# Turned adjacency made bytes by VectorE instead of ScalarE, its loads two halves a tile, x in four loads

## The chip, the cores and the metric

The kernel runs on the 8 cores of one Trainium2 chip, one batch element on each; every core gets the whole adjacency and all weights. The metric is device time in microseconds of the slowest core. Before the change it is 416.37 us, the median of three runs (416.08 to 417.02).

## The reference

Two graph layers over 2048 nodes with 256 features, each with a residual and a layer norm. The first scores all pairs of nodes through two weight matrices, the second has four heads with additive scores.

```python
# layer 0, per batch element
h1 = x @ W1; h2 = x @ W2; h3 = x @ W3
e = leaky_relu(h1 @ h2.T, 0.2)
e = where(adj > 0, e, -1e12)
x = layernorm(x + relu(softmax(e) @ h3))
# layer 1: 4 heads of 64
q = (x @ W).reshape(N, 4, 64)
e = leaky_relu(e_src[:, None] + e_dst[None, :], 0.2)     # q times the two halves of a
e = where(adj > 0, e, -9e15)
x = layernorm(x + elu(softmax(e) @ q))
```

## The kernel before

**Two stages.** `build_dense` is layer 0 and the matmul for q, in 16 tiles of 128 rows; `build_heads` is layer 1. Each engine has its own program, with its instructions in an order written out by hand; semaphores join them, and an engine that waits holds all that stands behind the waiting instruction.

**A tile of layer 0.** In loop step t, TensorE makes the scores of tile t + 1 in four banks (`make_e`, L399; a ring of three banks in PSUM, so the fourth bank needs VectorE's first mask of that tile), turns the high parts of the probabilities of tile t (`turn_p`, L432), multiplies them with h3 (`make_pv_high`, L446 and L447), turns the normalised rows of tile t - 1 (`turn_x1`, L465), makes q from them (`make_q`, L475), and ends with the low parts (`make_pv_low`, L454). In even steps it makes the next two tiles' y besides (`make_y`, L382). VectorE takes the reciprocal of the denominators (`invert`, L788), masks the four banks (`mask`, L753), makes residual, moments and the normalised rows (L795 to L816), the low part of the turned rows (L821), the mask values of tile t + 2 from the adjacency (`make_bias`, L732), in even steps the low part of y (`low_y`, L716), and splits the probabilities of tile t + 1 into high and low (L775, L782). ScalarE does the leaky relu, the exponentials (L575, L587) and the copies from PSUM (L595 for the turned probabilities, L603, L609, L614, L616, and L556 for y). GpSimd makes the reciprocal deviation (L319) and sums q (L348).

**The turned adjacency.** Layer 1 needs the adjacency turned, as bytes in SBUF: `adjT`, where an edge is the byte 0x40. It comes in 32 halves of 128 x 1024 int32, 512 KB each, through two buffers (`adjT_in`). ScalarE's `linked` (L563) makes a half into bytes by a relu with a huge scale, and VectorE's `turned_edges` (L738) then ANDs a whole tile of them to 0x40. Which step does which half is said by `links`: two halves a step (one between the first two copies of turned probabilities, one at the end of the step), and three in steps 5 to 8 (`THREE_LINKS`); all are done in step 13. The SP queue issues the load of half n + 2 where half n is done.

**The SP queue** also issues the loads of the adjacency rows (L240), the turning of the low parts of the probabilities as transposing transfers (`turn_low`, L266), x in one load of 2 MB ahead of the loop (L294), and the broadcast of the s rows in step 9 (L274, L278).

**The extended W.** W with eight columns for the score vectors and a scale; VectorE makes its columns early, `scale_w` stands at the end of step 0, ScalarE's `extended_w` (L622, L624) in step 1 behind the first `linked` there, and VectorE's `low_extended_w` (L851) in step 1.

**Towards the heads.** From step 10 on ScalarE makes the masks of head 0 for the first eight target tiles (`near_step`, L1234, listed in `NEAR_STEPS`), and VectorE cuts them by the edges (`near_cut`, L1330 and L1332, listed in `NEAR_CUTS`). The rest of the near steps and cuts stands at the end of the layer and at the start of the heads. There ScalarE makes the masks of the other half (`far_step`) and then whole ones, VectorE cuts them, and TensorE sums over them (L1153).

Of the kernel before, what the change touches and what calls it, by code (L numbers as in the profile page):

```python
# [19 lines left out]
P = 128  # L20
# [7 lines left out]
ALU = mybir.AluOpType  # L28
# [9 lines left out]
HUGE = 2.0 ** 100  # L38
# [9 lines left out]

NEAR_STEPS = {10: (0, 1), 11: (2, 3), 12: (4, 5), 13: (6, 7), 14: (8,), 15: (9, 10, 11, 12), 16: (13, 14)}
NEAR_CUTS = {11: (0,), 12: (1, 2), 13: (3, 4), 14: (5,)}  # L50

THREE_LINKS = (5, 6, 7, 8)
D_READY = {10: (0, 9), 12: (9, 11), 14: (11, 13), 16: (13, 15)}
# [6 lines left out]
def build_dense(nc, sems, st, s_first, edge_rows, xT, x, adj, adj_turned, w1T, w2T, W3, W, a):  # L60
# [16 lines left out]
    with ExitStack() as ctx:  # L77
# [6 lines left out]
        def sem(name):  # L84
            return sems.enter_context(nc.semaphore(name))
# [59 lines left out]
        xT_loaded = [sem(f"xT_loaded{b}") for b in range(NB)]  # L145
        x_loaded = sem("x_loaded")
        adj_full = [sem(f"adj_full{half}") for half in range(2)]
# [19 lines left out]
        linked_full = sem("linked_full")  # L167
        adjT_full = sem("adjT_full")
        e_made = sem("e_made")
# [49 lines left out]

        def links(t):  # L220

            n = 2 * t + sum(u < t for u in THREE_LINKS)
            if t in THREE_LINKS:
                return n, n + 1, n + 2
            return (n, None, n + 1) if n < 2 * NT else (None, None, None)

        def turned_with(t):

            ended = [n for n in links(t - 1) if n is not None]
            return [n // 2 for n in ended if n % 2 == 1]  # L230

        def makes_y(t):

            return (t + YT) // YT if t % YT == 0 and t + YT < NT else None

        def sync_program(sp):
# [17 lines left out]
            def load_turned_edges(n):  # L254
                j, half = divmod(n, 2)
                if n > 1:
                    sp.wait_ge(linked_full, n - 1)
                sp.dma_start(adjT_in[:, half], adj_turned[j * P:(j + 1) * P, half * EDGE_HALF:(half + 1) * EDGE_HALF]
                             ).then_inc(adjT_loaded[half], 16)
# [20 lines left out]

            def load_linked_after(n):

                if n is not None and n + 2 < 2 * NT:
                    load_turned_edges(n + 2)

            load_turned_edges(0)
            load_turned_edges(1)
            for half in range(2):
                load_edges(1, half)
            for half in range(2):  # L290
                load_edges(2, half)
            for half in range(2):
                turn_low(0, half)
            sp.dma_start(x_all[:], x.rearrange("(t p) c -> p t c", p=P)).then_inc(x_loaded, 16)  # L294
            for t in range(NT - 1):
                begin, middle, end = links(t)
                load_linked_after(begin)
                if t + 3 < NT:
                    load_edges(t + 3, 0)
                load_linked_after(middle)  # L300
                if t + 3 < NT:
                    load_edges(t + 3, 1)
                if t == S_PART_AT[0]:
                    spread_s(0)
                turn_low(t + 1, 0)
                load_linked_after(end)
                turn_low(t + 1, 1)
            spread_s(1)
            sp.wait_ge(edge_turned_full, 1)
# [237 lines left out]
        def scalar_program(act):  # L547
# [10 lines left out]

            def linked(n):

                j, half = divmod(n, 2)
                act.wait_ge(adjT_loaded[half], 16 * (j + 1))
                nc.scalar.activation(adjT[:, j, half * EDGE_HALF:(half + 1) * EDGE_HALF], adjT_in[:, half], ACT.Relu,  # L563
                                     scale=HUGE, saturate=False).then_inc(linked_full, 1)

            def high_h3(unit):
# [88 lines left out]
            for t in range(NT - 1):  # L655
                if t > 0:
                    relu(t - 1)
                high_pT(t, 0)
                begin, middle, end = links(t)
                if begin is not None:  # L660
                    linked(begin)
                high_pT(t, 1)
                if t == 1:
                    extended_w()
                leaky(t + 1, 0)
                if middle is not None:
                    linked(middle)
                if t in S_PART_AT:
                    copy_s_part(S_PART_AT.index(t))
                if t in NEAR_STEPS:  # L670
                    near_steps(t, 0)
                high_pT(t, 2)
                if t > 0:
                    high_x1T(t - 1)
                leaky(t + 1, 1)
                leaky_maximum(t + 1)
                high_pT(t, 3)
                exponentials(t + 1, 0)
                exponentials(t + 1, 1)
                if makes_y(t) is not None:  # L680
                    high_y(makes_y(t))
                if t > 0:
                    copy_q(t - 1)
                if end is not None:
                    linked(end)
                if t in NEAR_STEPS:
                    near_steps(t, 1)
# [13 lines left out]
            near_steps(NT - 1, 2)  # L701
            near_steps(NT - 1, 3)
            high_x1T(NT - 1)
            near_steps(NT, 0)
            copy_q(NT - 1)
            near_steps(NT, 1)

        def vector_program(dve):
# [25 lines left out]

            def turned_edges(j):

                dve.wait_ge(linked_full, 2 * j + 2)
                nc.vector.tensor_scalar(adjT_words[:, j, :], adjT_words[:, j, :], EDGE_BITS, None, ALU.bitwise_and  # L738
                                        ).then_inc(adjT_full, 1)

# [49 lines left out]
            def residual(t):  # L790
                s = t % 2
                dve.wait_ge(gat_full, t + 1)
                if t == 0:
                    dve.wait_ge(x_loaded, 16)
                nc.vector.tensor_tensor(gat[:], gat[:], x_all[:, t, :], ALU.add).then_inc(summed_full, 1)  # L795
# [94 lines left out]
            for t in range(NT - 1):  # L890
                if t > 0:
                    invert(t - 1)
                if t in D_READY:
                    st.ready_d(dve, *D_READY[t])
                mask(t + 1, 0)
                if t > 0:
                    for j in turned_with(t):
                        turned_edges(j)
                    residual(t - 1)
                    moments(t - 1)  # L900
# [13 lines left out]
                mask(t + 1, 3)  # L914
                row_maximum(t + 1)
                if t > 0:
                    low_x1T(t - 1)
# [7 lines left out]
                if makes_y(t) is not None:  # L925
                    low_y(makes_y(t))
                split_high(t + 1, 0)
                split_low(t + 1, 0)
# [3 lines left out]
                split_low(t + 1, 1)  # L932
                if t == 0:
                    scale_w()
            L = NT - 1
# [6 lines left out]
            st.near_cut(dve, 6)  # L942
            normalise(L - 1)
            st.near_cut(dve, 7)
            low_x1T(L - 1)
            st.near_cut(dve, 8)
            st.near_cut(dve, 9)
            invert(L)
# [4 lines left out]
            add_eps(L)  # L953
            st.near_cut(dve, 10)
            normalise(L)
            low_x1T(L)
            st.near_cut(dve, 11)
            st.near_cut(dve, 12)

# [5 lines left out]
        stage.pT_lo_full = pT_lo_full  # L965
        stage.pT_turned, stage.adjT_full, stage.q_summed = pT_turned, adjT_full, q_summed
        stage.edge_turned_full, stage.ones_made = edge_turned_full, ones_made
# [3 lines left out]
def build_heads(nc, sems, st, s_rows, out):  # L971
# [16 lines left out]
    with ExitStack() as ctx:  # L988
# [257 lines left out]
        def scalar_program(act):  # L1246
# [35 lines left out]
            nc.scalar.activation(s_turned_sb[:], acc[0:H * NT, 3, 0:P], ACT.Copy).then_inc(s_turned_full, 1)  # L1282
            near_step(act, NT - 1)
            first_high_part(1)
            first_high_part(2)
            for j in range(5):
                far_step(j)
# [46 lines left out]
        def near_cut(dve, j):  # L1334
            dve.wait_ge(st.adjT_full, j + 1)
            dve.wait_ge(near_step_full, j + 1)
            cut(0, j, near, near_mask_full)
# [9 lines left out]
        def vector_program(dve):  # L1347
# [108 lines left out]

            dve.wait_ge(st.sd_full, NT)
            nc.vector.tensor_reduce(d_top[:], sd[:, H:2 * H, :], AX.X, ALU.max).then_inc(d_top_part, 1)
            ready_d(dve, NT - 1, NT)
            for k in range(NT - SPREAD):  # L1460
# [6 lines left out]
                                    ).then_inc(top_diagonal_full, 1)  # L1467
            near_cut(dve, 13)
            dve.wait_ge(top_spread, 1)
# [12 lines left out]
            low_part(0, FIRST[2], 3)  # L1482
            for j in range(14, NT):
                near_cut(dve, j)
# [78 lines left out]
def two_graph_layers(nc, xT, x, adj, adj_turned, w1T, w2T, W3, W, a, out):  # L1563
# [8 lines left out]
    with ExitStack() as ctx:  # L1572
# [24 lines left out]
        st.pT_lo_full = dense.pT_lo_full  # L1597
        st.adjT_full, st.edge_turned_full, st.ones_made = dense.adjT_full, dense.edge_turned_full, dense.ones_made
        heads = build_heads(nc, ctx, st, s_rows, out)
# [53 lines left out]
```

## Time and profile before

| | |
|---|---|
| median of three runs | 416.37 us |
| profiled execution | 416.83 us |
| its span, longest core (core 6) | 415.0 us |
| shortest core (core 3) | 408.6 us |
| mean granted clock | 0.979 to 0.986 |
| TensorE busy | 375.3 us, 90% |
| VectorE busy | 331.0 us, 80% |
| ScalarE busy | 303.7 us, 73% |

The span goes from a core's first to its last instruction. Busy time of TensorE has modelled ends. A granted clock of 1.00 is the higher of its two levels, 2.4 GHz. In lists of waits the engine and line that stood still come first, then what ended the wait, the sum in us, the number of times and the longest. In the timeline the columns are the start and the length in us, the engine, the line, the operation, what it writes and reads, and in brackets the idle time ahead of it and what ended that.

### The profile page before, as it was taken

To read this page: it belongs to the slowest core of one execution; us is meant where nothing else is said; L and a number is where in the kernel's file an instruction comes from. 1 tells how busy PE (TensorE), PEld (TensorE's weight loads), DVE (VectorE), ACT (ScalarE), POOL (GpSimd) and SP (SyncE) were. 2 spreads that over 40 slices of the span, in tenths; PEclk is the share of its full clock that TensorE was granted. 3 is DMA by queue.
4 is the path that set the end of the run, shared out by engine and by line. 5 is a ranking of instruction groups with operands and counts; after the bars stand their busy time and mean duration, and the time that the engine had idled before them with its cause. 6 is when DMAs were issued, how large, how long until landed. Compare 5 with 4: busy or idle time off the path is not lost.

```text
span 414.9 us, 14225 instructions; the slowest of 8 cores (408.6 to 415.0 us)
## 1 busy us (share of the span) xinstructions
PE 375.3 (90%) x6189; PEld 308.6 (74%) x6189; DVE 331.0 (80%) x785; ACT 303.7 (73%) x381; POOL 36.4 (9%) x52
## 2 busy tenths in 40 slices
PE   8898949999998897899999998899997998999990
PEld 8755636777666565568766777798997998999990
DVE  2499658686883892996998976899997999988985
ACT  2537566688568557678887886699999999999143
POOL 0300000010110010110011111100000000000021
PEclk9999989999999999999999999899999999999997
DMA  7945999599676978979786214033100402000014
GB/s 196 259 162 160 241 278 211 150 218 215 192 165 186 263 157 201 219 204 245 203 203 184 46 28 109 3 107 87 73 5 22 137 5 55 6 3 5 5 66 141
DMA packets 51192, 56.16 MB, mean 135 GB/s; under 512 B 35437, under 2 KB 40762, under 8 KB 50746
## 3 DMA queue, kind: packets, MB, share of 16 engines
q1 hardware_dynamic: 50698, 53.66, 49.3%
q0 software_dynamic: 432, 1.60, 2.0%
q8 instruction: 48, 0.79, 0.7%
q14 instruction: 14, 0.11, 0.1%
HBM read 43.12 MB, written 2.14 MB: 109 GB/s over the span
## 4 chain that ended last, share of the span: by engine, by line
DVE 27%; ACT 25%; PE 20%; DMA 13%; issue 10%; SPq 2%; POOL 1%; POOLq 0%; DVEq 0%; ACTq 0%
ACT masks L1234 16%; DMA adjT_in<-adj_turned 9%; PE e_ps L399 7%; DVE masks L1330 4%; DVE masks L1332 4%; DVE probs L775 3%; DMA probs<-xT 3%; PE out_ps L446 2%; PE out_ps L447 2%; ACT probs L587 2%; PE out_ps L454 2%; DVE probs L753 2%; DVE values L1361 2%; ACT probs L575 2%; DVE probs L782 2%
## 5 line engine op out<-in xcount | busy, mean ns | idle before, releaser
L1153 PE MATMUL acc<-v,masks 128*128 128x65 f16 x4096 | 129.5, 193 | 5.7 <-DVE masks L1332 4.0
L1153 PEld LDWEIGHTS acc<-v,masks 128*128 128x128 fp8e4 x4096 | 128.5, 97 | 6.7 <-DVE masks L1332 5.0
L1234 ACT ACTIVATE masks<-probs,d_huge 128x2048 fp8e4<-128x2048 f32 (+1 forms) x64 | 108.3, 1774 | 0.0
L446 PE MATMUL out_ps<-h_hi,pT_hi 128*128 128x257 f16 x256 | 60.8, 277 | 6.6 <-ACT pT_hi L595 5.0
L447 PE MATMUL out_ps<-h_lo,pT_hi 128*128 128x256 f16 x256 | 60.4, 275 | 0.0
L399 PE MATMUL e_ps<-xT_hi,y_hi 128*128 128x512 f16 x128 | 48.6, 380 | 3.0 <-DVE bankmax L753 2.1
L1330 DVE SCALAR_TENSOR_TENSOR masks<-masks,adjT 128x512 int32<-128x512 int32 (+1 forms) x80 | 46.2, 577 | 6.0 <-ACT masks L1234 6.0
L399 PE MATMUL e_ps<-xT_hi,y_lo 128*128 128x512 f16 x128 | 48.5, 379 | 0.0
L399 PE MATMUL e_ps<-xT_lo,y_hi 128*128 128x512 f16 x128 | 48.5, 379 | 0.0
L1332 DVE TENSOR_TENSOR masks<-masks,adjT 128x512 int32<-128x512 int32 (+1 forms) x80 | 46.3, 579 | 0.0
L753 DVE CUSTOM_DVE_ANT_0 probs<-e_ps,edge_bias 128x512 f32<-128x512 f32 x64 | 43.4, 682 | 0.8 <-PE e_ps L399 0.7
L595 ACT ACTIVATE pT_hi<-pT_ps 128x512 f16<-128x512 f16 x64 | 37.8, 591 | 7.8 <-PE pT_ps L432 7.8
L563 ACT ACTIVATE adjT<-adjT_in 128x1024 fp8e4<-128x1024 int32 x32 | 34.1, 1065 | 12.0 <-DMA adjT_in<-adj_turned 12.0
L782 DVE TENSOR_TENSOR probs<-probs 128x1024 f16<-128x1024 f32 x32 | 39.2, 1225 | 1.1
L446 PEld LDWEIGHTS out_ps<-h_hi,pT_hi 128*128 128x128 f16 x256 | 25.3, 99 | 14.4 <-ACT pT_hi L595 7.4
L603 ACT ACTIVATE gat<-out_ps,rden 128x256 f32<-128x256 f32 x16 | 7.6, 475 | 38.8 <-DVE rden L788 38.8
L575 ACT ACTIVATE probs<-probs 128x1024 f32<-128x1024 f32 x32 | 33.6, 1053 | 2.6 <-DVE bankmax L753 2.6
L587 ACT ACTIVATE probs<-probs,shift 128x1024 f32<-128x1024 f32 x32 | 35.0, 1150 | 0.0
L775 DVE CAST probs<-probs 128x1024 f16<-128x1024 f32 x32 | 28.1, 878 | 5.3 <-ACT probs L587 5.2
L454 PE MATMUL out_ps<-h_hi,pT_lo 128*128 128x257 f16 x256 | 31.4, 274 | 0.0
L447 PEld LDWEIGHTS out_ps<-h_lo,pT_hi 128*128 128x128 f16 x256 | 25.3, 99 | 4.1
L454 PEld LDWEIGHTS out_ps<-h_hi,pT_lo 128*128 128x128 f16 x256 | 25.1, 98 | 3.6
(147 smaller groups left out, 538.1 us busy)
## 6 DMA issues: line engine op xcount, KB each, us to landing
adj_in<-adj SPq DMA_DIRECT2D x32, 512.0 KB, 5.3
adjT_in<-adj_turned SPq DMA_DIRECT2D x32, 512.0 KB, 5.7
probs<-s_rows SPq DMA_DIRECT2D x3, 1024.0 KB, 5.2
probs<-xT SPq DMA_DIRECT2D x4, 512.0 KB, 11.4
x_all<-x SPq DMA_DIRECT2D x1, 2048.0 KB, 13.5
out<-x_all SPq DMA_DIRECT2D x16, 128.0 KB, 1.8
v<-values POOLq DMA_DIRECT2D x3, 520.0 KB, 5.7
q<-w SPq DMA_DIRECT2D x2, 256.0 KB, 8.2
```

The lines of the kernel that those rows point to most:

```text
L399: ins = nc.tensor.matmul(e_ps[:, n % E_RING, :], y[:, slot, k, row:row + P], xt[:, bank, k, :], start=(i == 0), stop=(i == 3 * KC - 1))
L446: nc.tensor.matmul(out_ps[:, 0:C + 1], w_hi, h3_hi[:, j, :], start=(j == 0), stop=False)
L447: ins = nc.tensor.matmul(out_ps[:, 0:C], w_hi, h3_lo[:, j, :], start=False, stop=False)
L454: ins = nc.tensor.matmul(out_ps[:, 0:C + 1], pT_lo[:, (2 * t + half) % LOW_RING, m, :], h3_hi[:, j, :], start=False, stop=(j == NT - 1))
L575: nc.scalar.activation(p_f32[:, cols], p_f32[:, cols], ACT.Prelu, alpha=ALPHA).then_inc(leaky_full, 1)
L587: nc.scalar.activation(p_f32[:, cols], p_f32[:, cols], ACT.Exp, bias=shift[:, t % 2:t % 2 + 1]).then_inc(probs_full, 1)
L753: nc.vector.tensor_tensor_reduce(out=p_f32[:, cols], in0=e_ps[:, n % E_RING, :], in1=edge_bias[:, cols], scale=1.0, scalar=-3e38, op0=ALU. ...
L782: nc.vector.tensor_tensor(p_lo[:, cols], p_f32[:, cols], p_hi[:, cols], ALU.subtract).then_inc(p_lo_full, 1)
L1153: ins = nc.tensor.matmul(into, weights, v[:, h % 2, l, j, m], start=(first and unit == m == l == 0), stop=True, skip_group_check=True)
L1234: nc.scalar.activation(masks[:, slot(NT * h + j), 0, cols], s_row, ACT.Relu, bias=d_huge[:, h, j:j + 1], scale=HUGE, saturate=False).then_ ...
L1330: nc.vector.scalar_tensor_tensor(out=mask_words[:, slot(NT * h + j), 1, words], in0=at, scalar=EDGE_BITS, in1=edges, op0=ALU.bitwise_xor, ...
L1332: nc.vector.tensor_tensor(at, at, edges, ALU.bitwise_and).then_inc(full, 1)
```

## The change

The turned halves become the work of VectorE alone: one instruction reads int32, compares with zero and writes 2.0 or 0 as a byte (2.0 is the byte 0x40), so that ScalarE's `linked` and the AND fall away. Every step does two halves, the even one behind the first mask and the odd one ahead of the split; the last three stand behind the loop. Their loads take fixed places in the SP queue. x comes in four loads, the first ahead of the adjacency rows of tile 2 and the others at the ends of steps 0 to 2. `scale_w` moves forward in step 0, and `extended_w` to its end. Two near cuts and one near step move from the end of the layer into the heads, and `copy_q` of the last tile goes ahead of two near steps.

```diff
-NEAR_STEPS = {..., 15: (9, 10, 11, 12), 16: (13, 14)}
+NEAR_STEPS = {..., 15: (9, 10, 11), 16: (12, 13)}
-THREE_LINKS = (5, 6, 7, 8)
...
             load_turned_edges(0)
             load_turned_edges(1)
             for half in range(2):
                 load_edges(1, half)
+            load_x(0)
             for half in range(2):
                 load_edges(2, half)
             for half in range(2):
                 turn_low(0, half)
-            sp.dma_start(x_all[:], x.rearrange("(t p) c -> p t c", p=P)).then_inc(x_loaded, 16)
             for t in range(NT - 1):
-                begin, middle, end = links(t)
-                load_linked_after(begin)
+                load_turned_edges(2 * t + 2)
                 if t + 3 < NT:
-                    load_edges(t + 3, 0)
-                load_linked_after(middle)
-                if t + 3 < NT:
-                    load_edges(t + 3, 1)
+                    for half in range(2):
+                        load_edges(t + 3, half)
                 if t == S_PART_AT[0]:
                     spread_s(0)
                 turn_low(t + 1, 0)
-                load_linked_after(end)
+                if t < NT - 2:
+                    load_turned_edges(2 * t + 3)
                 turn_low(t + 1, 1)
+                if t < 3:
+                    load_x(t + 1)
+            load_turned_edges(2 * NT - 1)
...
-            def linked(n):
-                j, half = divmod(n, 2)
-                act.wait_ge(adjT_loaded[half], 16 * (j + 1))
-                nc.scalar.activation(adjT[:, j, half * EDGE_HALF:(half + 1) * EDGE_HALF], adjT_in[:, half], ACT.Relu,
-                                     scale=HUGE, saturate=False).then_inc(linked_full, 1)
...
                 if t > 0:
                     copy_q(t - 1)
-                if end is not None:
-                    linked(end)
+                if t == 0:
+                    extended_w()
...
             near_steps(NT - 1, 2)
-            near_steps(NT - 1, 3)
             high_x1T(NT - 1)
+            copy_q(NT - 1)
             near_steps(NT, 0)
-            copy_q(NT - 1)
             near_steps(NT, 1)
...
-            def turned_edges(j):
-                dve.wait_ge(linked_full, 2 * j + 2)
-                nc.vector.tensor_scalar(adjT_words[:, j, :], adjT_words[:, j, :], EDGE_BITS, None, ALU.bitwise_and
-                                        ).then_inc(adjT_full, 1)
+            def turned_edges(n):
+                j, half = divmod(n, 2)
+                dve.wait_ge(adjT_loaded[half], 16 * (j + 1))
+                nc.vector.tensor_scalar(adjT[:, j, half * EDGE_HALF:(half + 1) * EDGE_HALF], adjT_in[:, half], 0.0, 2.0,
+                                        ALU.is_gt, ALU.mult, saturate=False).then_inc(linked_full, 1)
...
                 mask(t + 1, 0)
+                turned_edges(2 * t)
                 if t > 0:
-                    for j in turned_with(t):
-                        turned_edges(j)
                     residual(t - 1)
...
                 row_maximum(t + 1)
+                if t == 0:
+                    scale_w()
...
                     low_y(makes_y(t))
+                if t < NT - 2:
+                    turned_edges(2 * t + 1)
                 split_high(t + 1, 0)
...
             normalise(L - 1)
+            turned_edges(2 * NT - 3)
             st.near_cut(dve, 7)
             low_x1T(L - 1)
             st.near_cut(dve, 8)
-            st.near_cut(dve, 9)
+            turned_edges(2 * NT - 2)
             invert(L)
...
-            st.near_cut(dve, 11)
-            st.near_cut(dve, 12)
+            st.near_cut(dve, 10)
+            turned_edges(2 * NT - 1)
...
-            near_step(act, NT - 1)
+            near_step(act, NT - 2)
             first_high_part(1)
             first_high_part(2)
+            near_step(act, NT - 1)
```

## Rows read from the trace of the kernel before

**Rows 1.** The cores: span and granted clock.
```profile
core 1: 412.6 us, clock 0.982
core 3: 408.6 us, clock 0.986
core 6: 415.0 us, clock 0.985
```
**Rows 2.** Stretches of core 6: length, TensorE busy (count), granted clock, DMA share, GB/s.
```profile
45.77:65.00 19.23, 14.13 (x99) 0.91 0.91 265
65.00:78.67 13.67, 13.67 (x110) 1.00 0.86 191
78.67:91.21 12.54, 12.54 (x98) 1.00 0.80 145
149.08:168.10 19.02, 15.63 (x110) 0.91 0.93 197
65.00:234.72 169.72, 161.07 (x1227) 0.99 0.80 193
```
**Rows 3.** Waits of ScalarE on core 6.
```profile
ACT adjT L563 <- DMA adjT_in<-adj_turned: 12.5, 7, 2.6
```
**Rows 4.** Waits of ScalarE on core 3.
```profile
ACT adjT L563 <- DMA adjT_in<-adj_turned: 4.7, 4, 1.9
```
**Rows 5.** Timeline of core 6's SP queue, the load behind x.
```profile
38.68 3.23 SPq L258 DMA_DIRECT2D adjT_in<-adj_turned  x1
```
**Rows 6.** DMA issues: count, KB each, median us from issue to landing.
```profile
adjT_in<-adj_turned SPq DMA_DIRECT2D x32, 512.0 KB, 5.6
```
**Rows 7.** Timeline of ScalarE, core 6, tile 1.
```profile
52.98 1.06 ACT L563 ACTIVATE adjT<-adjT_in 128x1024 fp8e4<-128x1024 int32 x1 [2.52 <-DMA adjT_in<-adj_turned]
```
**Rows 8.** Timeline of VectorE, core 6, tile 1.
```profile
49.31 0.15 DVE L788 RECIPROCAL rden<-out_ps 128x1 f32<-128x1 f32 x1
...
55.83 0.71 DVE L851 TENSOR_TENSOR w_ext_lo<-q,w_ext_hi 128x528 fp32r<-128x528 f32 x1 [3.64 <-ACT w_ext_hi L624]
```
**Rows 9.** Timeline of TensorE, core 6, tile 1.
```profile
57.80 0.69 PE L465 MATMUL x_ps<-ident,x_all 128*128 128x128 f32 x2 [5.10 <-DVE x_all L816]
```
**Rows 10.** Groups by line and shape, core 6: busy us, mean ns, idle before.
```profile
L563 ACT ACTIVATE adjT<-adjT_in 128x1024 fp8e4<-128x1024 int32 x32 | 34.1, 1065 | 12.5 <-DMA adjT_in<-adj_turned 12.5
...
L732 DVE TENSOR_SCALAR edge_bias<-adj_in 128x1024 bf16<-128x1024 int32 x32 | 23.0, 723 | 0.0
...
L738 DVE TENSOR_SCALAR adjT<-adjT 128x512 int32<-128x512 int32 x16 | 6.6, 422 | 0.0
...
L782 DVE TENSOR_TENSOR probs<-probs 128x1024 f16<-128x1024 f32 x32 | 39.2, 1225 | 1.1
...
L1234 ACT ACTIVATE masks<-s_near,d_huge 128x1024 fp8e4<-128x1024 f32 x16 | 18.2, 1146 | 0.6 <-DMA s_near<-s_first 0.6
```
**Rows 11.** Timeline of VectorE, core 6, from tile 4 into tile 5.
```profile
103.12 0.69 DVE L716 TENSOR_TENSOR y_lo<-y_ps,y_hi 128x512 f16<-128x512 f32 x1 [2.27 <-ACT y_hi L556]
103.73 1.06 DVE L775 CAST probs<-probs 128x1024 f16<-128x1024 f32 x1
...
111.27 0.41 DVE L816 TENSOR_SCALAR x_all<-gat,meanvar,rstd 128x256 f32<-128x256 f32 x1
```
**Rows 12.** Timeline of ScalarE, core 6, tile 4.
```profile
98.14 0.60 ACT L595 ACTIVATE pT_hi<-pT_ps 128x512 f16<-128x512 f16 x1 [0.86 <-PE pT_ps L432]
...
102.49 0.60 ACT L556 ACTIVATE y_hi<-y_ps 128x512 f16<-128x512 f32 x1
```
**Rows 13.** Timeline of TensorE, core 6, tile 5.
```profile
111.74 0.44 PE L465 MATMUL x_ps<-ident,x_all 128*128 128x128 f32 x2
```
**Rows 14.** Timeline of ScalarE, core 3, tile 10.
```profile
181.41 1.15 ACT L1234 ACTIVATE masks<-s_near,d_huge 128x1024 fp8e4<-128x1024 f32 x1 [2.87 <-DMA s_near<-s_first]
```
**Rows 15.** Timeline of TensorE's weight loads, core 6, head 1.
```profile
313.74 1.03 PEld L1153 LDWEIGHTS acc<-v,masks 128*128 128x128 fp8e4 x32 [1.40 <-DVE masks L1332]
```
**Rows 16.** Timeline of VectorE, core 1, tile 1.
```profile
50.31 0.15 DVE L788 RECIPROCAL rden<-out_ps 128x1 f32<-128x1 f32 x1
```

More of the change, by code:

```diff
@@ L47 @@
 S_PART_AT = (9, 14)
-NEAR_STEPS = {10: (0, 1), 11: (2, 3), 12: (4, 5), 13: (6, 7), 14: (8,), 15: (9, 10, 11, 12), 16: (13, 14)}
+NEAR_STEPS = {10: (0, 1), 11: (2, 3), 12: (4, 5), 13: (6, 7), 14: (8,), 15: (9, 10, 11), 16: (12, 13)}
 NEAR_CUTS = {11: (0,), 12: (1, 2), 13: (3, 4), 14: (5,)}
-THREE_LINKS = (5, 6, 7, 8)
 D_READY = {10: (0, 9), 12: (9, 11), 14: (11, 13), 16: (13, 15)}
@@ L145, in build_dense @@
         xT_loaded = [sem(f"xT_loaded{b}") for b in range(NB)]
-        x_loaded = sem("x_loaded")
+        x_loaded = [sem(f"x_loaded{quarter}") for quarter in range(4)]
         adj_full = [sem(f"adj_full{half}") for half in range(2)]
@@ L167, in build_dense @@
         linked_full = sem("linked_full")
-        adjT_full = sem("adjT_full")
         e_made = sem("e_made")
@@ L218, in build_dense @@
         ones_made = sem("ones_made")
[L220 to L230, printed above, removed]
         def makes_y(t):
@@ L279, in spread_s, with load_x @@
                              ).then_inc(s_part_loaded[part], 16)
-            def load_linked_after(n):
-                if n is not None and n + 2 < 2 * NT:
-                    load_turned_edges(n + 2)
+            def load_x(quarter):
+                tiles = slice(quarter * NT // 4, (quarter + 1) * NT // 4)
+                sp.dma_start(x_all[:, tiles], x[tiles.start * P:tiles.stop * P].rearrange("(t p) c -> p t c", p=P)
+                             ).then_inc(x_loaded[quarter], 16)
             load_turned_edges(0)
@@ L658, in scalar_program @@
                 high_pT(t, 0)
-                begin, middle, end = links(t)
-                if begin is not None:
-                    linked(begin)
                 high_pT(t, 1)
-                if t == 1:
-                    extended_w()
                 leaky(t + 1, 0)
-                if middle is not None:
-                    linked(middle)
                 if t in S_PART_AT:
@@ L792, in residual @@
                 dve.wait_ge(gat_full, t + 1)
-                if t == 0:
-                    dve.wait_ge(x_loaded, 16)
+                if t % (NT // 4) == 0:
+                    dve.wait_ge(x_loaded[t // (NT // 4)], 16)
                 nc.vector.tensor_tensor(gat[:], gat[:], x_all[:, t, :], ALU.add).then_inc(summed_full, 1)
@@ L932, in vector_program @@
                 split_low(t + 1, 1)
-                if t == 0:
-                    scale_w()
             L = NT - 1
@@ L953, in vector_program @@
             add_eps(L)
-            st.near_cut(dve, 10)
+            st.near_cut(dve, 9)
             normalise(L)
             low_x1T(L)
-            st.near_cut(dve, 11)
-            st.near_cut(dve, 12)
+            st.near_cut(dve, 10)
+            turned_edges(2 * NT - 1)
         stage = Store()
@@ L965, in build_dense @@
         stage.pT_lo_full = pT_lo_full
-        stage.pT_turned, stage.adjT_full, stage.q_summed = pT_turned, adjT_full, q_summed
+        stage.pT_turned, stage.linked_full, stage.q_summed = pT_turned, linked_full, q_summed
         stage.edge_turned_full, stage.ones_made = edge_turned_full, ones_made
@@ L1334, in near_cut @@
         def near_cut(dve, j):
-            dve.wait_ge(st.adjT_full, j + 1)
+            dve.wait_ge(st.linked_full, 2 * j + 2)
             dve.wait_ge(near_step_full, j + 1)
@@ L1457, in vector_program @@
             dve.wait_ge(st.sd_full, NT)
+            dve.wait_ge(st.linked_full, 2 * NT)
             nc.vector.tensor_reduce(d_top[:], sd[:, H:2 * H, :], AX.X, ALU.max).then_inc(d_top_part, 1)
@@ L1467, in vector_program @@
                                     ).then_inc(top_diagonal_full, 1)
-            near_cut(dve, 13)
+            near_cut(dve, 11)
             dve.wait_ge(top_spread, 1)
@@ L1482, in vector_program @@
             low_part(0, FIRST[2], 3)
-            for j in range(14, NT):
+            for j in range(12, NT):
                 near_cut(dve, j)
@@ L1597, in two_graph_layers @@
         st.pT_lo_full = dense.pT_lo_full
-        st.adjT_full, st.edge_turned_full, st.ones_made = dense.adjT_full, dense.edge_turned_full, dense.ones_made
+        st.linked_full, st.edge_turned_full, st.ones_made = dense.linked_full, dense.edge_turned_full, dense.ones_made
         heads = build_heads(nc, ctx, st, s_rows, out)
```

## The prediction

> **What bounds the kernel now.** The first view is that of the cores: eight cores do the same work on other data, and the time is that of the slowest [rows 1]. Core 3 is 6.4 us shorter than core 6 at the same granted clock, so core 6 holds something that is neither arithmetic nor clock. The second is the table of the first layer by TensorE's own tiles, cut where it starts the scores of the next tile [rows 2]. Even tiles that nothing disturbs take 13.67 us (tiles 2, 4, 10 and 12 agree to the hundredth; tile 2 stands), an odd one 12.54 (tile 3; the even ones are longer by the making of y). Tile 1 takes 19.23 and tile 8 19.02. So TensorE sets the pace of this stage, and what is to be won is what stands above that pace. Tiles 2 to 13 took 169.72 us, and six of each kind would be 157.26: 12.5 us too much.
>
> The third view, the waits, names the thief: ScalarE stood seven times, 12.5 us in all, ahead of `linked` for the turned adjacency, on core 3 four times and 4.7 us [rows 3, 4]. The difference of 7.8 us in waiting goes with 6.4 us in span. The loads come late for two reasons. Tiles 5 to 8 turn three halves each from two buffers, where the other tiles turn two, and tile 1's load stood behind x: its issue alone took 3.23 us on the SP queue [rows 5], where the median load lands after 5.6 us [rows 6]. ScalarE is in order, so a late half holds the copies of the turned probabilities, and these hold TensorE.
>
> In tile 1 the chain is longer [rows 7 to 9]: `linked` waits 2.52 us, the extended W stands behind it, VectorE waits 3.64 us for its high part, and the normalised tile reaches TensorE 5.10 us late. The clock of that tile is 0.91 for it.
>
> **The change part by part.** Of ScalarE, 32 `linked` of 1.065 us go, of VectorE 16 ANDs of 0.422; VectorE gets 32 `turned_edges` of 1024 words [rows 10]. A VectorE instruction overlaps its successor by some 0.08 us (the y_lo at 103.12 lasts 0.69 and the cast starts at 103.73 [rows 11]), so the slot of an AND is 0.34.
>
> *What a turned half costs on VectorE.* No row shows VectorE write bytes of this type. The nearest is `make_bias`: the same source, size and pair of operations, written as bf16, 0.723 us, slot 0.64. The upper bound is the two-source pass over as many elements, 1.225 us, slot 1.15 [rows 10]. The lower is an AND over the half as it counts words in the old code, 0.34. I take 0.64. The Trainium skill, "DVE: opcode table, instruction layouts, handler registers and perf-mode slots", section 7, has a one-source instruction with an fp8 stream reach the two-port mode at two elements per cycle, which is `make_bias`'s rate and not the slower row's; by that the sum is the one below, and no run so far shows it.
>
> *Where it lies.* The even half takes the place of the AND after the first mask: 0.30 more ahead of the residual, the moments and the normalised tile. The odd half stands behind `low_y` and ahead of the split of the probabilities: 0.64 more, in even tiles with no cover. ScalarE's relief doesn't give it back there: in tile 4 ScalarE has waited for TensorE at 98.14 and runs without a gap from there to y_hi [rows 12], so y_lo stays at 103.12 when `linked` is gone. In the odd tile that follows VectorE is therefore 0.94 later with the normalised tile. Today this is due without any slack: it runs from 111.27 to 111.68, and TensorE takes it at 111.74 [rows 11, 13]. So each odd tile gets 0.94 of TensorE's waiting. In odd tiles the odd half falls in the gap that the split has for the exponentials, and in even tiles the normalised tile is early: nothing there.
>
> *The stalls that go.* Each half is now loaded into the buffer just freed and is needed one tile later, about 13 us, against a median landing of 5.6 [rows 6]; tiles 3 and 4 show this pace of two a tile without a stall. On the SP queue the even half stands ahead of the edges of tile t + 3, the odd one between the two transposes, x in quarters behind the second of them; nothing that they pass is due in less than half a tile. Tiles 2 to 13: 6 x 13.67 + 6 x (12.54 + 0.94) = 162.9 against 169.72: **-6.8 us**. If the 0.94 finds cover, -12.5; at 1.15 a slot it is 1.96, and -0.7.
>
> *Tile 1.* x's first quarter is issued ahead of the edges of tile 2, and the extended W is ready before the tile starts. VectorE's 3.64 goes, so 1.46 of the 5.10 stays, plus 0.94: 2.4. With 12.54 of work and 0.7 for a part of the lost clock (bounds 0 and 1.6, which is 19.23 less 12.54 and 5.10) it takes 15.6: **-3.6 us** (-2 to -5).
>
> *What comes late next.* In tile 10 the first near step waits for the s rows; core 3 stands there 2.87 us [rows 14], core 6 takes the undisturbed 13.67. A core that comes to it sooner waits longer: between 0 and 2.87, I take **+1.4**. In tiles 11 to 14 the near cuts fill VectorE besides: **+0.5** (0 to 2).
>
> *The end of the layer and the heads.* Three halves move behind the loop. One stands ahead of the last low part but one: **+0.3** (0 to 0.64); the other two take places of near cuts, nothing. Two near cuts go behind the first values, where VectorE has room ahead of the far half. One more near step of ScalarE (1.146 us, slot 1.04 [rows 10]) goes ahead of the far steps: ScalarE leads there until TensorE waits for its masks at 313.7 to 321, for 0.9 to 1.4 us each [rows 15], so it passes on: **+1.0** (0 to 1.1).
>
> *The sum* on core 6: -6.8 - 3.6 + 1.4 + 0.5 + 0.3 + 1.0 = -7.2, span 415.0 to 407.8. But the slowest core becomes another. Today core 6 loses by its waits. When these are gone the start decides, and core 1 inverts tile 0 at 50.31 where core 6 does at 49.31 [rows 16, 8]: 408.8. The profiled execution took 416.83 for a span of 415.0, so 1.8 lies around it: 410.6. It was 0.46 above the median of the three runs, 416.37, which makes **410.2 us**.
>
> **The rivals.**
> *One result per cycle.* VectorE writes bytes at the slower row's rate: 13 pairs of 1.15 instead of 0.64. Each odd tile from 3 to 13 loses 1.02 more, tile 1 as much, tiles 11 to 14 another 0.8 in all: 410.2 + 6.1 + 1.0 + 0.8 = **418.1, slower**. It turns at a slot of about 1.05 us, above which the gain is used up. For it speaks that no row shows the type; against it that `make_bias` has the same source and operations.
> *The wait moves to VectorE.* The loads stay late, and the wait for them now stands ahead of the masks. The place is `turned_edges`, the price core 6's 12.5 us less the 2.5 of tile 1: 410.2 + 10 = **420.2, slower**. It decides from a landing of some 12 us on; the transfer share of 0.91 in tile 1 and 0.93 in tile 8 [rows 2] speaks for it, the even pace and the median of 5.6 against it.
> *The addition is covered.* ScalarE without `linked` brings the exponentials forward, VectorE's 0.94 falls in gaps, and TensorE keeps 26.2 a pair: 410.2 - 5.6 = **404.6**. The fit of the odd tile (no slack in tile 5) speaks against it; for it, that ScalarE's 34 us of `linked` leave the stage.
> *The stalls were not ScalarE's.* The cores start unequally and meet at the memory; the waits go on in other places (the s rows, the transposes), as on core 3, which has few waits of `linked`, gains little by their end, and pays the near cuts, the end and the heads: 408.6 + 1.8 + 1.8 = **412.2**, faster by a percent.
>
> **How the numbers follow.** Forecast, 406 to 412: 0.42. The stalls were not ScalarE's: 0.18. Covered: 0.15. One result per cycle: 0.10; there the tail and the tile of the s rows still decide between 415 and 419, so 0.03 of it is a time like before. The wait moves: 0.12. Left over, nothing gained: 0.03. A difference of 0.2%, 0.8 us, is what a measurement of this kernel tells from none. Faster: 0.42 + 0.18 + 0.15 + 0.02 = 0.77; the same: 0.06; slower: 0.17. The range goes from 403.5 (covered, and all of tile 1's five) to 418 (one result per cycle); without the two slower rivals it would be 403.5 to 414.
>
> **What would show each step.** In the profile after, the turned halves stand on VectorE at 0.69 to 0.73 us (1.2: first rival). ScalarE has no wait for turned edges, and VectorE has none or short ones (over 1 us several times: second rival). By TensorE's tiles, even ones stay at 13.7, odd ones at 13.3 to 13.6 with waits of half to one us for the normalised tile (12.5: covered). Tile 1 is at 15 to 16, without the wait for the high extended W. The wait for the s rows in tile 10 grows on the slow cores, the cores lie within 3 us of each other, and the waits for masks around 315 us of the old span are passed on a microsecond later. Wrong would be the forecast if odd and even tiles both became longer than today's undisturbed ones, or if the heads took more than 2 us longer.

## The result and the profile after

The changed kernel takes 412.82 us, 0.9912 of the time before (interval 0.9887 to 0.9937): 3.6 us less, where 6.2 less were forecast. It lies above the 406 to 412 of the forecast and inside the whole range. The profiled execution took the same 412.82, with a span of 411.0. The cores after, which answer to [rows 1], name the span and the granted clock:

```profile
core 2: 411.0 us, clock 0.989
core 3: 409.0 us, clock 0.990
core 4: 409.5 us, clock 0.990
core 5: 406.0 us, clock 0.987
core 6: 407.1 us, clock 0.987
```

Core 6 has gone from 415.0 to 407.1, more than forecast (407.8). But the time is that of the slowest core, and this is now core 2. Core 3, which had few waits before, has gained nothing (408.6, now 409.0): it starts 1.9 us later (44.71 to 46.62), wins 4.0 in tile 1 (18.51 to 14.48), and loses 0.4 in tiles 2 to 13 and 2.1 behind them. The difference between the forecast and the time therefore lies in what core 2 does and core 6 doesn't. Stretches of core 6 first (from the start of a tile's scores to that of the next: length, TensorE busy and its count, clock, DMA share, GB/s), the answer to [rows 2]:

```profile
46.31:60.80 14.49, 12.76 (x99) 1.00 0.78 205
60.80:74.46 13.66, 13.66 (x110) 1.00 1.03 228
74.46:87.88 13.42, 12.64 (x99) 1.00 0.85 212
...
60.80:224.73 163.93, 158.57 (x1227) 1.00 0.83 199
```

They are tile 1, tile 2, tile 3, and tiles 2 to 13 together. Even tiles kept their 13.67, odd ones went from 12.54 to 13.42, and no tile of this core is at 16 or 19 us any more. The same view of core 2, tile 10 and then tiles 2 to 13:

```profile
169.63:186.11 16.48, 14.17 (x111) 1.00 0.85 216
...
61.32:228.66 167.34, 158.94 (x1228) 1.00 0.81 196
```

Tile 10 takes 16.48 where core 6 takes 13.66 (169.12 to 182.78 there), and tile 11 0.6 more too, so core 2 is 3.4 us longer over tiles 2 to 13. Its waits (who stood still, then what ended the wait, sum, times, longest) say what it stood for:

```profile
ACT masks L1208 <- DMA s_near<-s_first: 3.5, 1, 3.5
...
DVE scale L817 <- POOL scale L323: 1.7, 1, 1.7
```

The first is for the s rows, ahead of the first near step; core 6 before stood 0.6 us there [rows 10] and stands 0.2 now. The second is `scale_w`, which in its new place can come ahead of GpSimd's result; on no core did VectorE wait there before. ScalarE's line for the turned adjacency [rows 3, 4] is gone from every core. The new instruction, by groups of line and shape on core 2 (busy us, mean ns, idle before), answers to [rows 10]:

```profile
L710 DVE TENSOR_SCALAR adjT<-adjT_in 128x1024 fp8e4<-128x1024 int32 x32 | 24.2, 758 | 0.4 <-DMA adjT_in<-adj_turned 0.3
L703 DVE TENSOR_SCALAR edge_bias<-adj_in 128x1024 bf16<-128x1024 int32 x32 | 22.7, 714 | 0.0
```

### The profile page after: what moved, and what is told of

Same layout as the page of the kernel before. It is cut to its first block, busy times and chain, and to the rows that moved or that the text cites. A ratio compares the mean times of both kernels' runs of the same rounds, so it can differ in the third digit from the quotient of the medians.

```text
span 411.0 us, 14216 instructions; the slowest of 8 cores (406.0 to 411.0 us)
## 1 busy us (share of the span) xinstructions
PE 373.6 (91%) x6189; PEld 307.3 (75%) x6189; DVE 344.1 (84%) x801; ACT 273.9 (67%) x349; POOL 37.3 (9%) x52
## 4 chain that ended last, share of the span: by engine, by line
DVE 34%; ACT 26%; issue 17%; PE 14%; DMA 5%; POOL 2%; SPq 1%; DVEq 0%; POOLq 0%; ACTq 0%
ACT masks L1208 17%; PE e_ps L385 5%; DVE probs L725 4%; DVE masks L1305 4%; DVE masks L1307 4%; DVE adjT L710 3%; ACT probs L566 3%; DVE probs L747 3%; DMA probs<-xT 2%; PE out_ps L432 2%; PE out_ps L433 2%; PE out_ps L440 2%; DVE values L1336 2%; DMA s_near<-s_first 2%; DMA s_first<-s_rows_sb 1%
## 5 line engine op out<-in xcount | busy, mean ns | idle before, releaser
L1127 PE MATMUL acc<-v,masks 128*128 128x65 f16 x4096 | 131.3, 194 | 6.3 <-DVE masks L1307 3.9
L432 PE MATMUL out_ps<-h_hi,pT_hi 128*128 128x257 f16 x256 | 59.8, 274 | 3.8 <-ACT pT_hi L574 1.9
L433 PE MATMUL out_ps<-h_lo,pT_hi 128*128 128x256 f16 x256 | 59.5, 273 | 0.0
L574 ACT ACTIVATE pT_hi<-pT_ps 128x512 f16<-128x512 f16 x64 | 36.9, 591 | 13.8 <-PE pT_ps L418 13.7
L747 DVE CAST probs<-probs 128x1024 f16<-128x1024 f32 x32 | 25.2, 787 | 1.1 <-ACT probs L566 1.0
L418 PEld LDWEIGHTS pT_ps<-ident,probs 128*128 128x128 f16 x256 | 19.5, 98 | 8.1 <-DVE probs L747 0.5
```

The source lines that it names most:

```text
L432: nc.tensor.matmul(out_ps[:, 0:C + 1], w_hi, h3_hi[:, j, :], start=(j == 0), stop=False)
L433: ins = nc.tensor.matmul(out_ps[:, 0:C], w_hi, h3_lo[:, j, :], start=False, stop=False)
L747: nc.vector.tensor_copy(p_hi[:, cols], p_f32[:, cols]).then_inc(p_hi_full, 1)
L1127: ins = nc.tensor.matmul(into, weights, v[:, h % 2, l, j, m], start=(first and unit == m == l == 0), stop=True, skip_group_check=True)
```

## The experiments

Tiles are counted here from the start of one tile's scores to the next, as above. Expectations that give 12.1 or 11.85 for tile 1 and 14.5 or 15.2 for tile 10 count from one reciprocal of the denominators to the next; the change between runs can be read by either.

**The loads, without the move.** The rest of the change stays (the new loads and their order, x in four, the early scale and extended W, the moved near steps), but ScalarE's `linked` makes the halves, one between the first two copies and one at the end of a step, and VectorE ANDs a tile.

```diff
                 high_pT(t, 0)
+                linked(2 * t)
                 high_pT(t, 1)
...
+                if t < NT - 2:
+                    linked(2 * t + 1)
...
                 mask(t + 1, 0)
-                turned_edges(2 * t)
                 if t > 0:
+                    turned_edges(t - 1)
...
-                if t < NT - 2:
-                    turned_edges(2 * t + 1)
                 split_high(t + 1, 0)
```

> The changed kernel with its new loads (two halves a tile, x in quarters, extended W early), but the turned halves made by ScalarE and ANDed by VectorE as before. Theory (late loads were the whole loss, VectorE's new work costs 0.9 us a pair of tiles): ScalarE waits for turned edges under 2 us in all, an undisturbed pair of tiles is 26.2 us instead of 27.08, TensorE waits for the normalised tile under 0.2 us in odd tiles; near 406 us, faster than the changed kernel's 412.8. Rival (ScalarE's relief is what counts): the waits of ScalarE for turned edges stay over 5 us, 414 to 416 us.

It took 404.83 us, 0.973 (0.9691 to 0.9768): 8 us less than the changed kernel. Core 6 by tiles (tile 1, 2, 3, and 2 to 13), and its group for `linked`:

```profile
48.02:61.94 13.92, 12.66 (x97) 1.00 0.80 234
61.94:75.60 13.66, 13.66 (x110) 1.00 1.03 251
75.60:88.14 12.54, 12.54 (x98) 1.00 0.70 194
...
61.94:220.17 158.23, 157.50 (x1227) 1.00 0.81 206
```
```profile
L549 ACT ACTIVATE adjT<-adjT_in 128x1024 fp8e4<-128x1024 int32 x32 | 34.1, 1064 | 0.0
```

ScalarE does all its 32 `linked` again and waits for none (idle 0.0, against 12.5 us before). TensorE keeps the old pace of 26.2 a pair, and tiles 2 to 13 lie 1.0 above the 157.26 that the undisturbed pairs make. So the gain needs no relief of ScalarE; it comes with the rest of the change, of which only x is taken singly below. VectorE's part costs 163.93 less 158.23, 5.7 us on core 6: 3.5 in tiles 2 to 10, 0.87 in each odd one, and 2.2 in tiles 11 to 13, where the near cuts stand besides.

**The odd half where VectorE waits.** In even tiles it stands ahead of `low_y` instead of behind it; there VectorE waits for y_hi anyway (2.27 us in [rows 11]).

```diff
                 if makes_y(t) is not None:
+                    turned_edges(2 * t + 1)
                     low_y(makes_y(t))
-                if t < NT - 2:
+                elif t < NT - 2:
                     turned_edges(2 * t + 1)
```

> The changed kernel, in even steps with the odd turned half ahead of the low part of y instead of behind it. Theory (its 0.7 to 1.06 us there are paid by TensorE in the next odd tile): the half falls in VectorE's wait of 2.3 us for y's high part, TensorE's wait for the normalised tile in odd tiles goes from 0.78 to under 0.2 us, a pair of tiles from 27.08 to about 26.4, and the time to 409. Rival (TensorE would wait for something else next, or the half is late there): pair stays at 27.0, time 412 to 413.

It took 408.33 us, 0.9804 (0.9768 to 0.984). Tiles 2 and 3 of core 6, then VectorE in tile 4 (start, length, idle before):

```profile
61.31:74.98 13.67, 13.67 (x110) 1.00 1.02 251
74.98:87.79 12.81, 12.57 (x98) 1.00 0.78 189
```
```profile
97.35 0.69 DVE L710 TENSOR_SCALAR adjT<-adjT_in 128x1024 fp8e4<-128x1024 int32 x1
99.71 0.69 DVE L687 TENSOR_TENSOR y_lo<-y_ps,y_hi 128x512 f16<-128x512 f32 x1 [1.67 <-ACT y_hi L542]
```

The half disappears in the gap, which shrinks from 2.27 to 1.67, TensorE's wait for the normalised tile in tile 3 falls from 0.78 to 0.24, and the odd tile from 13.42 to 12.81. What is left above 12.54 is 0.27, the even half's 0.30 of the prediction. So the odd half's place, not the work, was two thirds of the pair's price.

**The s rows stored earlier.** The SP queue stores them ahead of the step's two loads of edges (`store_s` is the first part of `spread_s`); the broadcast keeps its place.

```diff
                 load_turned_edges(2 * t + 2)
+                if t == S_PART_AT[0]:
+                    store_s(0)
                 if t + 3 < NT:
```

> The changed kernel with the store of the s rows issued ahead of the two edge loads of step 9, its broadcast behind them. Theory (the wait of up to 3.5 us for the s rows in tile 10 is what sets the slowest core apart): tile 10 takes 15.2 us on all cores instead of 15.4 to 18.8, the slowest core gains 1.5 to 3 us, time about 410.5. Rival (the broadcast then lands as late, since the transfers are what is full): tile 10 stays at 15.4 to 18.8, time 412 to 413.

It took 410.89 us, 0.9876 (0.9838 to 0.9914), 1.9 less than the changed kernel, though single runs of the two overlap (410.29 to 412.90, and 411.97 to 413.23). SP's queue on core 2, the store and the broadcast, in the changed kernel and then here:

```profile
167.05 0.37 SPq L259 DMA_DIRECT2D s_first<-s_rows_sb  x1
172.59 0.35 SPq L263 DMA_DIRECT2D s_near<-s_first  x1
```
```profile
165.00 0.35 SPq L257 DMA_DIRECT2D s_first<-s_rows_sb  x1
...
169.52 0.33 SPq L265 DMA_DIRECT2D s_near<-s_first  x1
```

In the changed kernel the queue stood for the store to land, with 5.5 us from one issue to the other and nothing between them. Here the loads of the edges are issued in that time, and the broadcast goes out 1.3 us before tile 10 starts on TensorE (169.52 against 170.83) instead of 3.0 after it (172.59 against 169.63). No core waits more than 0.3 us for the s rows, every core's tile 10 takes 13.67, and the spans lie between 406.0 and 408.9. Core 2's tile 10:

```profile
170.83:184.50 13.67, 13.67 (x111) 1.00 1.08 273
```

**The scale later.** `scale_w` behind the odd half, where GpSimd has long been done.

```diff
                 row_maximum(t + 1)
-                if t == 0:
-                    scale_w()
...
                     turned_edges(2 * t + 1)
+                if t == 0:
+                    scale_w()
                 split_high(t + 1, 0)
```

> The changed kernel with the scale of W on VectorE moved back from behind the row maximum to the end of step 0, ahead of the split. Theory (its wait for GpSimd holds tile 0 by 1.7 to 3.0 us on the cores where GpSimd is late): no wait there on any core, these cores invert tile 0 two us sooner, the slowest core gains 1 to 2 us: about 411.5. Rival (the wait is covered by ScalarE, or the extended W comes late instead and holds tile 1): tile 0 as long as now or tile 1 longer than 12.1, time unchanged at 412.8.

It took 412.47 us, 0.9901 (0.987 to 0.9932), no measurable difference from the changed kernel. VectorE no longer waits for GpSimd on any core, but ScalarE now stands 1.4 us on every core for the extended W's scale, and the slowest cores (5 and 6) are those with the longest waits for the s rows (3.6 and 3.9). The rival of the expectation held. Waits of core 5:

```profile
ACT masks L1208 <- DMA s_near<-s_first: 3.6, 1, 3.6
...
ACT q L601 <- DVE scale L817: 1.4, 1, 1.4
```

Tile 1 takes 14.74 or 14.75 on every core. In the changed kernel it took 14.48 or 14.49 on the five cores that hadn't waited and 14.78 or 14.79 on the three that had, so the later place costs all cores there what the wait cost three. What the wait costs ahead of tile 1 stays open, as the starts differ between runs by more.

**The near step back.** The near step that went into the heads stands at the end of the layer again.

```diff
-NEAR_STEPS = {..., 14: (8,), 15: (9, 10, 11), 16: (12, 13)}
+NEAR_STEPS = {..., 14: (8, 9), 15: (10, 11, 12), 16: (13, 14)}
...
-            near_step(act, NT - 2)
+            near_step(act, NT - 1)
             first_high_part(1)
             first_high_part(2)
-            near_step(act, NT - 1)
```

> The changed kernel with the near steps one place earlier again (two in step 14, three in 15), so that only one stands in the heads, as before the change. Theory (the near step ahead of the far steps is passed on through ScalarE's chain): from the last inversion to the end of the span 157.0 us instead of 158.1, time 411.8. Rival (ScalarE's order there is covered by TensorE, or the near step costs as much in step 14): 158.1 stays, or the tiles behind step 14 grow by a microsecond; 412.8.

It took 412.23 us, 0.9884 (0.9849 to 0.9919). From the last reciprocal of the layer to the end of the span it is 157.2 us on core 2 (407.1 less 249.89), against 158.1 (411.0 less 252.92) in the changed kernel; the two rows are

```profile
252.92 0.17 DVE L760 RECIPROCAL rden<-out_ps 128x1 f32<-128x1 f32 x1 [2.51 <-PE out_ps L440]
```
```profile
249.89 0.17 DVE L760 RECIPROCAL rden<-out_ps 128x1 f32<-128x1 f32 x1 [2.51 <-PE out_ps L440]
```

The other cores agree (157.1 to 157.6, against 158.1 or 158.2 on all). So the heads lost a microsecond by the moved step; in the time, 0.6, it lies within the spread.

**x in one load, in the first experiment's kernel.** One load of 2 MB behind the first transposes, as before the change; all else as there.

```diff
-            load_x(0)
...
+            sp.dma_start(x_all[:], x.rearrange("(t p) c -> p t c", p=P)).then_inc(x_loaded[0], 16)
             for t in range(NT - 1):
...
-                if t < 3:
-                    load_x(t + 1)
```

> The run with ScalarE making the turned halves on the new loads (404.8 us), but x in one load of 2 MB at its old place. Theory (x ahead of the third half is what held tile 1): ScalarE waits 2 to 3 us for turned edges in tile 1, which takes 14 to 16 us instead of 11.85, time 407 to 409. Rival (the extended W behind it was what held tile 1, and its early place suffices): tile 1 at 12 to 13, time 405.

It took 405.63 us, 0.9721 (0.9681 to 0.9762). The wait in tile 1 is back, 0.8 to 4.0 us on every core; core 6's tile 1 and ScalarE in it:

```profile
45.66:62.28 16.62, 13.93 (x99) 0.90 1.07 274
```
```profile
53.88 1.06 ACT L547 ACTIVATE adjT<-adjT_in 128x1024 fp8e4<-128x1024 int32 x1 [3.79 <-DMA adjT_in<-adj_turned]
```

That is 2.7 us above the 13.92 of the four loads, but the time is only 0.8 us longer, within the spread: the last cores here (5 and 6) are those with the longest tile 1, and with four loads they were those with the longest waits for the s rows (2 and 3, 4.0 and 3.3). That x holds up tile 1 is shown; that its split shortens the kernel is not. In the mean of the eight cores tile 1 takes 14.8 with x in one load and 13.7 in four, where it took 19.3 before the change. So x's split is the smaller part of what tile 1 gained; the larger came with the early extended W and the order of the queue, which no run takes apart.

**All of it together.** The scale later, the s rows early and the near step back, once on the first experiment's kernel (ScalarE makes the halves) and once on the changed kernel with the covered odd half (VectorE makes them). The edits are those above.

> The run with ScalarE making the turned halves on the new loads (404.8 us), with the s rows' store early, the scale of W behind the other halves of step 0, and the near step back out of the heads. Theory (the terms are separate and add): -1.9 for the s rows, -1.0 for the heads, 0 to -1 for the scale: 401 to 402 us, every tile 10 near 14.5 and no wait for s rows over 0.5 us. Rival (ScalarE, now with the halves again, has no room for near steps in step 14 or pays the s rows elsewhere): 403 to 405.

> The changed kernel with all four mends at once and VectorE still making the turned halves: odd half ahead of the low part of y, scale later, s rows' store early, near step back. Theory (the terms add): -4.5, -0.3, -1.9, -1.0 from 412.8: about 405, some 3 to 4 us more than with ScalarE on the same loads, all of it in odd tiles and in tiles 11 to 13. Rival (VectorE's order was the only fault of the move): within 1 us of the ScalarE version.

With ScalarE it took 401.66 us, 0.9638 (0.96 to 0.9677), the fastest of all; with VectorE 405.88, 0.9738 (0.9701 to 0.9775). Shortest and longest core of the former, and its tiles 2 to 13 on core 6:

```profile
core 0: 397.2 us, clock 0.986
...
core 7: 399.2 us, clock 0.989
```
```profile
59.04:216.74 157.70, 157.44 (x1227) 1.00 0.86 209
```

The cores lie within 2 us of each other, and core 6 is 0.4 above the undisturbed pairs. With VectorE the same stretch takes 159.98 and the cores spread further, by their starts. The 4.2 us between the two is what the move to VectorE costs with the odd half covered. On core 6 it is 2.3 in this stretch, 0.3 in tile 1 (13.87 and 14.15) and 1.0 from the start of the last scores to the last reciprocal (23.30 and 24.25); the rest is its start, and starts differ between runs.

## Why the prediction was off in size

The terms on core 6, as the prediction put them and as the stretches and spans show them:

| | forecast | measured | from |
|---|---|---|---|
| start of tile 1's scores | – | +0.5 | 45.77 to 46.31 |
| tile 1 | -3.6 | -4.7 | 19.23 to 14.49 |
| tiles 2 to 13, s rows and near cuts in them | -4.9 | -5.8 | 169.72 to 163.93 |
| behind them | +1.3 | +2.1 | what is left of the span |
| span | -7.2 | -7.9 | 415.0 to 407.1 |

**The price of a half held.** 0.64 a slot was taken; the instruction lasts 0.69 where nothing disturbs it, so the first rival falls. A pair takes 27.08 (13.66 and 13.42), where 27.15 was forecast, and the reason given is in the trace: TensorE waits 0.78 in tile 3 for the normalised tile, and in tile 1 1.53, where it was 5.10 [rows 9]:

```profile
55.11 0.44 PE L451 MATMUL x_ps<-ident,x_all 128*128 128x128 f32 x2 [1.53 <-DVE x_all L788]
...
82.19 0.44 PE L451 MATMUL x_ps<-ident,x_all 128*128 128x128 f32 x2 [0.78 <-DVE x_all L788]
```

In tile 1 the wait is 0.9 shorter than the 2.4 of the sum, and the granted clock went from 0.91 to 1.00, where 0.7 us had been kept for a lost part of it; some 0.4 us of other gaps came instead.

**The stalls were the loads'.** The second rival falls: VectorE waits for a turned half at most once on a core, 0.6 us. The third falls too: a pair is at 27.08, not at 26.2. Its 404.6 is the time of a kernel with pairs at 26.2; the first experiment has these because VectorE makes no halves there, and takes 404.83.

**The step that failed is the slowest core.** It was taken from the starts alone, core 6's sum and 1.0 us, with +1.4 in that sum for the s rows. As a mean over the cores 1.4 was about right: they wait 0 to 3.5 us in tile 10, 1.3 in the mean. But the time goes by the core that is last, and core 6 waits 0.2 us and core 2 3.5. Nor was the upper bound, 2.87 on core 3 [rows 14], the longest wait in that trace; core 7 stood 3.1:

```profile
ACT masks L1234 <- DMA s_near<-s_first: 3.1, 1, 3.1
```

That a core waits longer when it comes sooner isn't borne out as a rule: the mean was 1.7 us before the change, core 2 went from 0.5 to 3.5 and core 3 from 2.9 to 1.7. In the profile after, core 2 has 12.3 us from the issue of the store to the near step (167.05 to 179.34) and core 6 8.9 (166.53 to 175.38); why the transfers take longer on one core stays open. Core 2 pays 3.4 us more over tiles 2 to 13 than core 6 and 0.5 more by the start of tile 2, together the 3.9 by which it is longer. The cores lie within 5.0 us of each other where 3 was forecast; with the s rows stored earlier it is 2.9. The fourth rival said that waits go on in other places, the s rows first, and that a core like core 3 gains little: that part of it was right. That its 412.2 lies nearer the result than the forecast is in part luck, as it comes from core 3, and the last core is core 2; the larger gain on core 6 is the forecast's.

**A price left out.** `scale_w` was moved without asking what it waits for. GpSimd's result comes at 34.5 to 39.7 us before the change. On cores 0, 2 and 4 VectorE now wanted it at 40.1 to 40.9 and it wasn't there. Core 0:

```profile
43.12 0.15 DVE L817 TENSOR_SCALAR scale<-scale 128x1 f32<-128x1 f32 x1 [3.03 <-POOL scale L323]
```

**The smaller terms.** The heads cost 1.1 where 1.0 was forecast, and the near step's return gave it back. The near cuts were too small at 0.5 us for tiles 11 to 14: core 6 took 13.86, 14.26 and 13.83 for tiles 11 to 13, 1.45 above the pair's pace (13.42, 13.66, 13.42); with the s rows early it is 1.1 on this core, so some 0.3 belong to the s rows. And 1.16 stood there before the change already (13.39, 13.67 and 12.85, against 12.54, 13.67 and 12.54): the sum took all that tiles 2 to 13 had above the undisturbed pace for waits that go, and counted this as won. The next stretch, from the start of the last scores to TensorE's turning of the flags of rows without edges, went from 18.46 to 19.20. Together that is 2.2, above the upper bound of 2; a part of the second may be the half behind the loop, for which 0.3 stood in the sum. On core 6 these took the place of the 1.4 for the s rows, which did not come there, so that its sum came out near by luck. The lower end of the range, 403.5, adds up to 403.2 by its own terms (404.6 less the 1.4 between tile 1's 5 and 3.6).

**What wasn't seen.** The trace before [rows 11] shows VectorE idle for 2.27 us right ahead of the instruction behind which the odd half was put. The prediction counted the half there without cover, rightly for this order, and read the row only for its start; it is the place where the change could have been nearly free.

## What to carry to other kernels

When several cores do the same work, sum the terms for the core that will be last, not for the one that is last now, and take each wait on data from the core where it is longest: the wait of 3 us for the s rows was in the trace before the change, on cores that were not last then, and 3.5 us of it set the last core afterwards. Test the parts of a change apart: here the change without the move to another engine was worth 11 to 13 us, and the move gave about 8 of these back. Before work goes to an engine that is in order, look in its timeline for a wait just ahead of the place, and put it in front of that wait; and for an instruction that moves forward, read when its inputs are there on all cores.

## What the runs showed of the hardware

The turned half, int32 read and bytes written, lasts 0.688 us (median on core 6) for 1024 elements a partition, as long as the bf16 one (0.693). The Trainium skill, "DVE: opcode table, instruction layouts, handler registers and perf-mode slots", section 7, has a one-source instruction with an fp8 stream reach the two-port mode at two elements per cycle; the trace agrees so far as the byte write takes the time of the bf16 one and not the 1.2 us of the first rival.

In the even tiles 2 to 12 the odd half takes 1.06 us instead, on every core, each time where it meets GpSimd's sum of q. The cast behind it, which had met that sum before the change and taken 1.06 [rows 11], is at 0.68, so the pair lost nothing by it. With the odd half covered the half is at 0.69, and the cast meets the sum again and takes 1.06. VectorE and GpSimd in tile 4 of core 6:

```profile
100.40 1.06 DVE L710 TENSOR_SCALAR adjT<-adjT_in 128x1024 fp8e4<-128x1024 int32 x1
101.39 0.68 DVE L747 CAST probs<-probs 128x1024 f16<-128x1024 f32 x1
```
```profile
100.18 0.74 POOL L334 TENSOR_TENSOR q_sum<-q_sum,q 128x260 f32<-128x260 f32 x1 [5.94 <-ACT q L595]
```

The Trainium skill, "SBUF — State Buffer", section "Who interferes with whom", has VectorE in a two-port mode and GpSimd share one pair of ports, with the later one blocked until the other is through; the direction agrees, and the 0.37 us lost here are less than the 0.52 that GpSimd's instruction still had to run, on an engine whose spans are rough.

In the profile after, GpSimd starts the last step of the scale 6.7 to 10.3 us after its reduction over partitions, with no wait that the profile shows ("issue"). On the cores where this is over 9 us (0, 2 and 4) the reduction itself starts late too, at 31.0 to 32.5 us against 27.1 to 29.9, again behind "issue". It is these cores on which VectorE stood; in other runs with the early scale it stood on other cores. What fills that time, no run shows. On core 2:

```profile
31.03 1.14 POOL L320 PARTITION_ALL_REDUCE square_sum<-square_sum  x1 [11.13 <-issue]
41.40 0.59 POOL L323 TENSOR_TENSOR scale<-square_sum,minus_half 128x1 f32<-128x1 f32 x1 [9.23 <-issue]
```
